# Language-model tower: order of step 0 and products of the unit matrix at the start

## The edit

Two key and query tiles are loaded ahead of the small tables. TensorE multiplies the unit matrix by itself eight times before the first merge. The first sequence's values run in tile order 1, 0, 2, 3, the first of them ahead of the wait for the fourth query remainder. Score tile 1 of step 0 waits for two value remainders. In step 0 the second extension stands behind the first attention tile, and ScalarE and VectorE split the fourth query tile ahead of that extension's store and statistics.

```diff
+WARM = 8
...
             load_qk(0)
+            load_qk(1)
             sp.dma_start(pos_sb[:, :, :], pos).then_inc(pos_loaded, 16)
...
-            for c in range(1, NT):
+            for c in range(2, NT):
                 load_qk(c)
...
+            pe.wait_ge(consts_ready, 3)
+            for _ in range(WARM):
+                nc.tensor.matmul(fr[2][:, 0:P], ident[:, :], ident[:, :], start=True, stop=True)
+            pe.wait_ge(pads_zeroed, 2)
             key_query_merge(0)
-            pe.wait_ge(consts_ready, 3)
-            pe.wait_ge(pads_zeroed, 2)
             key_query_merge(1)
...
             queries(0, 0, 3)
+            pe.wait_ge(tern_step, 1)
+            values(0, 0, 1)
             pe.wait_ge(q_split, 4)
-            values(0, 0, 0)
-            pe.wait_ge(tern_step, 1)
-            for j in range(1, NT):
+            for j in (0, 2, 3):
                 values(0, 0, j)
...
             scores(0, 0, 0)
+            pe.wait_ge(v_split, 2)
             scores(0, 0, 1)
...
             queries(1, 1, 3)
-            extension(2, 1)
             pe.wait_ge(prob_ready, 4)
             queries(1, 1, 0)
             attend(0, 0)
+            extension(2, 1)
             pe.wait_ge(q_split, 8)
...
-            def value_half(f, j):
-                act.wait_ge(v_ready, 4 * f + (j + 1))
+            def value_half(f, j, place=None):
+                act.wait_ge(v_ready, 4 * f + ((j if place is None else place) + 1))
...
-            for j in range(NT):
-                value_half(0, j)
+            for place in range(NT):
+                value_half(0, (1, 0, 2, 3)[place], place)
...
+                if QV and not G:
+                    query_half(f, tiles[3], 3)
                 if TW:
                     store_ext(g, p, 1)
                     ln1_guess(g)
-                if QV:
+                if QV and G:
                     query_half(f, tiles[3], 3)
...
-            step(0, 0, tiles=(1, 2, 3, 0))
+            step(0, 0, G=False, tiles=(1, 2, 3, 0))
...
-            def value_rest(f, j):
-                dve.wait_ge(v_high, 4 * f + (j + 1))
+            def value_rest(f, j, place=None):
+                dve.wait_ge(v_high, 4 * f + ((j if place is None else place) + 1))
...
-            value_rest(0, 0)
+            value_rest(0, 1, 0)
             dve.wait_ge(tern_step, 4)
...
-            for j in range(1, NT):
-                value_rest(0, j)
+            for place in range(1, NT):
+                value_rest(0, (1, 0, 2, 3)[place], place)
...
+                if QV and not G:
+                    query_rest(f, tiles[NT - 1], NT - 1)
                 if TW:
                     dve.wait_ge(h_ext_ready, 2 * g + 2)
...
-                if QV:
+                if QV and G:
                     query_rest(f, tiles[NT - 1], NT - 1)
```

More of the change, by code:

```diff
@@ L987, in _, with step @@
             store_x(2, 0)
-            for j in range(NT):
-                value_half(0, j)
-            def step(b, p, QV=True, TW=True, FR=True, tiles=range(NT)):
+            for place in range(NT):
+                value_half(0, (1, 0, 2, 3)[place], place)
+            def step(b, p, G=True, QV=True, TW=True, FR=True, tiles=range(NT)):
                 f, g, e = b + 1, b + 2, b + 3
```

## The computation

```python
def _L0_tok_ref(sequences, emb_table, conv_w, conv_b, spos0, spos1):
    ...
    def softpos_axis1(x, spos):
        m = x[:, :n_subpos, :]
        sel = jax.nn.softmax(m, axis=1)
        ext = jnp.einsum('bjt,jk->bkt', sel, spos)
        return jnp.concatenate([x, ext], axis=1)
    x = emb_table[sequences] * jnp.sqrt(jnp.float32(EMBD_D)) + positional_encoding(seq_len, EMBD_D)[None]
    x = jnp.transpose(x, (0, 2, 1))
    xc = conv(x, conv_w) + conv_b[None, :, None]        # 3 taps, causal
    return jnp.concatenate([softpos_axis1(x, spos0), softpos_axis1(xc, spos1)], axis=1)

def _L0_attn_ref(hidden_states, w_qkv, b_qkv, w_out, b_out):
    qkv = jnp.einsum('bsh,oh->bso', hidden_states, w_qkv) + b_qkv
    q, k, v = jnp.split(qkv, 3, axis=-1)
    probs = softmax(jnp.einsum('bqh,bkh->bqk', q, k) / scaling, axis=-1)
    return jnp.einsum('bsh,oh->bso', jnp.einsum('bqk,bkh->bqh', probs, v), w_out) + b_out

def _L0_ffn_ref(x, weight, bias):
    scale = jnp.mean(jnp.abs(weight))
    w_t = jnp.clip(jnp.round(weight / (scale + EPS)), -1.0, 1.0)
    return jnp.einsum('bsi,oi->bso', x, w_t * scale) + bias

h = _L0_tok_ref(...)
h = h + _L0_attn_ref(_layernorm(h), ...)
h = h + _L0_ffn_ref(_layernorm(h), ...)
```

## Baseline

| What | Value |
|---|---|
| Time, median of 3 runs | 1734.48 us (1733.85 to 1736.85) |
| Profiled execution: own time, span | 1735.09 us, 1732.8 us |
| TensorE (PE) busy | 1714.7 us (99%) |
| VectorE (DVE), GpSimd (POOL), ScalarE (ACT) busy | 1231.8, 978.6, 911.6 us |
| TensorE's waits for a turned selector (extension, L576) | 8.4 us, 4 times, longest 6.4 us |
| TensorE's waits at the start and in the first values | 4.7 us and 1.6 us |
| A transposing transfer of a half, issue to landing, median | 2.4 us |

### One profiled run, no edit

How to read it: one execution, slowest core, us unless ns; L and a number is a source line. 1 busy time by engine, 2 the same in 40 slices (tenths; PEclk the granted TensorE clock), 3 DMA queues, 4 the chain that set the end, 5 groups by cost and what they waited for, 6 DMA issues and landing times.

```text
span 1732.8 us, 28690 instructions
## 1 busy us (share of the span) xinstructions
PE 1714.7 (99%) x7922; PEld 786.9 (45%) x7922; DVE 1231.8 (71%) x2944; ACT 911.6 (53%) x1771; POOL 978.6 (56%) x869
## 2 busy tenths in 40 slices
PE   8989999999999999999999999999999999999999
PEld 4534444444444444444444444444444444444444
DVE  5777776777777677776777777777766777776655
ACT  4454565555455554564545555554564545555533
POOL 3355565565656565565565656565555565655444
PEclk9999999999999999999999999999999999999999
DMA  5244444444435444444444434444444445445334
GB/s 186 58 80 107 98 101 106 115 103 115 108 83 115 106 112 112 94 102 107 113 105 115 105 83 117 106 109 115 85 107 110 110 103 121 95 94 110 89 76 110
DMA packets 530900, 181.32 MB, mean 105 GB/s; under 512 B 489136, under 2 KB 505520, under 8 KB 530864
## 3 DMA queue, kind: packets, MB, share of 16 engines
q1 hardware_dynamic: 526768, 172.50, 43.0%
q0 software_dynamic: 4096, 8.40, 2.2%
HBM read 22.94 MB, written 41.68 MB: 37 GB/s over the span
## 4 chain that ended last, share of the span: by engine, by line
PE 88%; DVE 4%; ACT 3%; issue 2%; SPq 1%; DMA 1%; POOL 0%; ACTq 0%; DVEq 0%; POOLq 0%
PE mm L549 23%; PE mm L550 23%; PE mm L551 23%; PE mm L623 6%; PE mm L622 6%; PE fr L559 1%; PE fr L560 1%; PE fr L561 1%; PE mm L630 1%; PE mm L638 1%; PE fr L576 1%; DMA sel_t_lo<-sel_n_lo 1%; PE fr L585 1%; PE fr L578 1%; PE fr L577 1%
## 5 line engine op out<-in xcount | busy, mean ns | idle before, releaser
L465 POOL TENSOR_TENSOR n_lo<-w_sb,n_hi 128x512 f16<-128x512 f32 x128 | 148.2, 1158 | 232.7 <-ACT n_hi L905 232.5
L458 POOL TENSOR_TENSOR w_sb<-w_sb 128x512 f16<-128x512 f32 x128 | 151.7, 1186 | 198.2 <-ACT w_sb L927 198.2
L909 ACT ACTIVATE q_hi<-mm,q_bias 128x512 f16<-128x512 f32 x128 | 87.7, 687 | 244.0 <-PE mm L551 244.0
L549 PE MATMUL mm<-vo_hi,nt_hi 128*128 128x512 f16 x512 | 194.1, 379 | 1.6 <-DVE q_lo L1153 1.6
L549 PE MATMUL mm<-nt_hi,m_hi 128*128 128x512 f16 x512 | 194.9, 381 | 0.0
L550 PE MATMUL mm<-nt_lo,m_hi 128*128 128x512 f16 x512 | 194.9, 381 | 0.0
L551 PE MATMUL mm<-nt_hi,m_lo 128*128 128x512 f16 x512 | 194.6, 380 | 0.0
L920 ACT ACTIVATE w_sb<-mm,s_bias 128x512 f32<-128x512 f32 x128 | 88.0, 687 | 202.6 <-DVE s_bias L1172 202.6
L551 PE MATMUL mm<-v_hi,pt_lo 128*128 128x512 f16 x512 | 194.1, 379 | 0.0
L550 PE MATMUL mm<-v_lo,pt_hi 128*128 128x512 f16 x512 | 194.1, 379 | 0.0
L551 PE MATMUL mm<-nt_hi,q_lo 128*128 128x512 f16 x512 | 194.1, 379 | 0.0
(11 more groups left out here) (146 smaller groups left out, 3389.7 us busy)
## 6 DMA issues: line engine op xcount, KB each, us to landing
out_h<-res SPq DMA_DIRECT2D x64, 256.0 KB, 2.7
out_h<-w_sb SPq DMA_DIRECT2D x64, 256.0 KB, 2.6
x_turn<-x_blk SPq DMA_DIRECT2D x31, 256.0 KB, 2.2
x_t<-x_turn SPq DMA_DIRECT2D x124, 64.0 KB, 2.7
w_sb<-in_w_qkv SPq DMA_DIRECT2D x8, 256.0 KB, 4.5
gathered_sb<-in_emb,idx POOLq DMA_INDIRECT x128
pt_hi<-w_sb SPq DMA_TRANSPOSE x128, 2.4
pt_lo<-w_sb SPq DMA_TRANSPOSE x128, 2.4
```

Source lines behind the costliest of these rows:

```text
L458: nc.gpsimd.tensor_tensor(out=p_lo[:, j, :], in0=prob[:, j, :], in1=p_hi[:, j, :], op=ALU.subtract).then_inc(p_split, 1)
L465: nc.gpsimd.tensor_tensor(out=n2_lo[:, j, :], in0=n2[:, j, :], in1=n2_hi[:, j, :], op=ALU.subtract).then_inc(n2_split, 1)
L549: nc.tensor.matmul(dst[:, :], a_hi(c), b_hi(c), start=(c == 0), stop=False)
L909: nc.scalar.activation(q_hi[:, j, :], mm[QUERY_BANK[j]][:, :], ACT.Identity, bias=q_bias[:, j:j + 1]).then_inc(q_high, 1)
```

## Forecast, written ahead of the run

The prediction took TensorE, busy for 99% of the span, to bound the kernel almost everywhere. Its terms, 3.5 us at step 1 and 1.0 us at the 216.23 us wait, summed to 4.5 us: 1730.0 us, range 1727.0 to 1732.6 us.

## Timing with the edit

Change in run time: -0.16%.

The changed kernel takes 1731.22 us (median of 18 runs, 1728.28 to 1734.84) against 1734.01 us (18 runs): ratio 0.9984, 95% interval 0.9977 to 0.9992, so 2.8 us or 0.16% less, with an interval of 1.4 to 4.0 us. The profiled execution took 1730.52 us; its span fell from 1732.8 to 1728.5 us.

A forecast was written before the change was run, and what follows sets the result against it.

The forecast's parts named there:

- The hole in step 0: Second extension's 6.39 us selector wait: filled by about 5.3 us of matmuls, next attention tiles about 7.5 us earlier; 3.5 us left at step 1.
- the landing of the selector: Step 1: the selector's low half, issued at 157.44 us, was to take 2.4 us to land, being there near 159.4 us.
- what VectorE gains: Up to step 1's selector issue: VectorE was to gain about 0.5 us, bringing the selector there near 159.4 us.
- The wait of 1.17 us in step 2: Wait at 216.23 us: should mostly go, as the layer norm then runs ahead of GpSimd's additions; 1.0 us in the sum.
- The sum: Whole forecast gain: 3.5 us left at step 1's extension plus 1.0 us from the wait at 216.23 us, 4.5 us.
- The new order of the values: Ahead of the convolution: avoids a 1.58 us wait but finds little, since x_lo is ready only at 80.63 us.
- The unit products: At the start: raise the clock sooner but find little; embedding ends at 14.25 us, its transposes already start at 14.73 us.
- The strongest way to slower: New short waits near 79, 85 and 135 us each drop the clock, some 2.3 us apiece, ending near 1738 us; slower 0.04.
- The wait for value remainders near 85 us: Second score tile needs two value remainders, the second at about 86.2 us, 0.85 us after its old start; selector's landing absorbs that.

## Looking back

### Why the prediction was right in its kind, and where it missed

The time fell by 2.8 us, where 4.5 us were forecast: inside the range that was given (1727.0 to 1732.6 us), and clear of no change, but 0.16% where the forecast was 0.26%. The main cause of the gain is the place of the second extension in step 0 (three matmuls that need the transposed selector, for which TensorE had waited 6.39 us). With that move alone the kernel took 2.0 us less (ratio 0.9990, interval 0.9981 to 1.0000); with the start alone it took the same time (ratio 1.0002, interval 0.9993 to 1.0010); and on a kernel whose loop does not wait for the selector behind step 2, the move alone was worth 2.7 us, with every run under every run without it.

Point by point:

- **The hole in step 0 closes, but most of it does not survive step 1: right.** It was argued that VectorE, ScalarE and the transfers hang on the extension itself, whose start is set by the landing of its selector, so that TensorE would run ahead of them and meet them again in step 1. It did: TensorE waited 1.74 us for ScalarE's copy of the convolution, 0.72 us for an exponential and 1.20 us for the next selector, none of which it had waited for before. With the move alone and counted from the prologue's second extension, the lead at step 1's extension was 2.6 us; 3.5 us were forecast.
- **The terms that were mis-sized there: the landing of the selector, and what VectorE gains.** For the landing 2.4 us was taken, the median of other transposing transfers. From the issue of this half to the extension that waited for it passed 2.6 us in step 0 before (105.91 to 108.52 us) and 3.4 us in step 2 before (212.82 to 216.23 us), but 3.6 us in step 1 of the changed kernel (154.66 to 158.25 us) and 2.9 us there with the move alone (158.08 to 161.01 us). The two issues of before:

```profile
105.91 1.20 SPq L285 DMA_TRANSPOSE sel_t_lo<-sel_n_lo  x1
...
212.82 1.20 SPq L285 DMA_TRANSPOSE sel_t_lo<-sel_n_lo  x1
```

  So a landing of 3.4 us was to be had from the trace of before. VectorE was to gain 0.5 us up to step 1. From the issue in step 0 to the one in step 1 the changed kernel gained 0.7 us, but the kernel with the move alone only 0.1 us; where the rest comes from stays open.
- **The wait of 1.17 us in step 2 goes since the layer norm runs ahead of GpSimd's additions: right for that step.** Four short VectorE instructions (128x4) of that layer norm took 1.2 us each before, one for each of GpSimd's additions (4.94 us for four), which wait for stores to HBM. Timelines of VectorE and GpSimd before:

```profile
166.24 1.20 DVE L1130 SCALAR_TENSOR_TENSOR rstd<-mv,rstd 128x4 f32<-128x4 f32 x1 [0.68 <-ACT rstd L865]
167.48 1.19 DVE L1133 SCALAR_TENSOR_TENSOR rstd<-rstd 128x4 f32<-128x4 f32 x1
168.70 1.19 DVE L1136 SCALAR_TENSOR_TENSOR rstd<-rstd 128x4 f32<-128x4 f32 x1
169.92 1.19 DVE L1139 SCALAR_TENSOR_TENSOR rstd<-mv,rstd 128x4 f32<-128x4 f32 x1
...
166.16 4.94 POOL L475 TENSOR_TENSOR res<-h,attn_bias 128x512 f32<-128x512 f32 x4 [5.71 <-DMA out_h<-res]
```

  In the changed kernel GpSimd's additions start at 163.61 us, and the same four are done at 162.28 us:

```profile
161.52 0.17 DVE L1140 SCALAR_TENSOR_TENSOR rstd<-mv,rstd 128x4 f32<-128x4 f32 x1 [0.68 <-ACT rstd L873]
161.72 0.16 DVE L1143 SCALAR_TENSOR_TENSOR rstd<-rstd 128x4 f32<-128x4 f32 x1
161.92 0.16 DVE L1146 SCALAR_TENSOR_TENSOR rstd<-rstd 128x4 f32<-128x4 f32 x1
162.12 0.16 DVE L1149 SCALAR_TENSOR_TENSOR rstd<-mv,rstd 128x4 f32<-128x4 f32 x1
...
163.61 4.95 POOL L478 TENSOR_TENSOR res<-h,attn_bias 128x512 f32<-128x512 f32 x4 [5.42 <-DMA out_h<-res]
```

  From there to step 2's extension TensorE lost nothing, and the lead grew by 1.3 us; 1.0 us was forecast. The Trainium skill, page "SBUF — State Buffer", section "SBUF: two separate sides", says that a VectorE instruction with two inputs in SBUF and a GpSimd instruction that reads SBUF exclude each other for the whole instruction; the trace agrees, 1.2 us beside GpSimd against 0.16 us alone. But the meeting was put off by one step and not removed: in step 2 of the changed kernel the same four took 1.2 us each again (from 213.65 us), and the chain that had issued the selector 8.3 us sooner in step 2 (204.54 against 212.82 us) issued it 3.2 us sooner in step 3 (259.48 against 262.63 us), where TensorE waited 0.47 us for it. The loop goes on so, the four beside GpSimd in about every other step: in the five kernels traced that do not turn the selector first, each of the 25 waits for a selector from step 2 on stands one step behind such a meeting, in which the four took 4.0 us or more together instead of 0.65 us. Not every meeting is followed by a wait.
- **What step 2 has, the end has: not in these kernels, and the step that the sum left out.** The sum ended at 216 us and took for granted that the loop keeps a lead. From the extension of step 2 to the last one, 27 steps on, passed 1406.31 us before, 1407.74 us in the changed kernel and 1408.52 us with the move alone. With the selector turned ahead of the store of the turned embedding, another transfer of SyncE, it was 1404.63 or 1404.64 us in all three kernels that had this, and the move's lead of 3.21 us at step 2 was 3.22 us at the end. So the loop's waits for the selector are what takes the time: 1.4 us more in the changed kernel's profiled execution than before, of a lead of 5.95 us, and 2.2 us more of 3.9 us with the move alone. That a TensorE which is ahead loses more there is not shown: with the start alone, where step 2's extension stood 0.25 us later than before, the loop took 1407.57 us, and with the values in the old order, 5.73 us ahead, 1409.20 us. The medians leave the size open as well: turning the selector first was worth 2.9 us on the kernel before and 3.1 us on the changed one, so the change itself was worth 2.8 us with the selector's waits and 3.0 us without, a difference well inside the intervals.
- **The new order of the values finds nothing: borne out by the trace.** The convolution waited for x_lo, the low half of the turned embedding, as said; with the old order step 2 stood 0.2 us later, in an execution that had started 0.4 us late. The medians lie 1.5 and 2.8 us under the kernel before, with overlapping intervals, so a small effect of the order later on is not excluded.
- **The unit products find little since the embedding is nearly waited for: right in time, though the profiled execution looks otherwise.** The matmuls behind the products did run faster: the first sixteen of the merge took 10.15 us before and 8.03 us in the changed kernel. In its profiled execution the first rows landed 1.35 us sooner and TensorE was 1.64 us ahead at the first extension. With the start alone the embedding began at 13.28 us, TensorE waited 1.42 us for it and kept 0.57 us, and the time did not move. In a third execution with this start (the changed kernel with the selector turned sooner) that wait was 1.95 us, the granted clock fell to 0.50 behind it, and the first extension came 0.95 us later than before. The embedding began at 12.21 to 13.28 us in the four kernels traced with the new start and at 12.92 to 13.96 us in the four with the old one. The ranges overlap, so a lead there belongs to the execution in good part; whether the order of the loads shifts the landing by a little was not tried by itself.
- **The strongest way to slower, three new waits that each drop the clock: one of three.** The wait of 2.72 us ahead of the convolution did drop the granted clock to the lower level, and its matmuls then followed each other after 0.43 us instead of 0.22 us, some 1.7 us over about eight. The second extension of step 0 showed none of it: it started without a wait, 1.88 us sooner than before. The wait for value remainders near 85 us did not come in the changed kernel, and the later waits of 1.74 us and less dropped nothing.

### What to carry to other kernels

A wait taken from the busiest engine is worth what the other engines' chain leaves of it: follow the lead to the next thing that the chain delivers, and on through the loop, until it meets an arrival or the end. Where a loop's busiest engine waits in some steps for the last transfer of a chain, if only for 0.2 to 0.8 us as here, try to shorten that transfer's way first: the order of two transfers on SyncE was worth 2.9 us, filling the hole of 6.39 us 2.0 us. And compare a lead at the start with another execution before it is booked to an edit.

### What the runs showed of the hardware

- A wait of 2.72 us in the changed kernel was followed by TensorE's lower clock level, 1.2 GHz (granted 0.50 from 79 to 81 us), and so were the one of 6.39 us before (0.50 from 109 to 112 us) and one of 1.95 us with the selector turned first (0.50 from 16 to 18 us), while waits of 1.42, 1.58 and 1.74 us left it at the higher one, 2.4 GHz (granted 1.00). A hole that an edit moves can thus cost more than it was long. Behind the one-column products (128x1), where TensorE counts as busy, it fell in some executions and not in others, with the same instructions ahead: 0.72 with the start alone and 1.00 in the changed kernel, in the window from 44 to 56 us (before: 0.86).
- One short VectorE instruction can be held through more than one of GpSimd's: in step 0 of the changed kernel the first of the four (109.90 us) took 3.13 us beside additions of 1.23 us each and ended with the last of them, the others 0.16 us.
- The same transposed half took 2.6 to 3.6 us from issue to the start of its reader, where that waited for it, and with the issue 0.65 us sooner in step 0 the reader did not start sooner (108.75 against 108.52 us).
